# Layer 0 of a two-layer block: TensorE's waits on zero, and on values that it has waited for before, are left out

### What is the reference?

```python
h = _layernorm(x) * (1 + ca) + sa
q, k, v, u = split(h @ Wqkvu.T + bqkvu)           # 16 heads of 8
q, k = _lrpe(silu(q)), _lrpe(silu(k))             # t*cos, t*sin of theta * position
out = (q @ k^T) @ v                               # as q @ (k^T @ v)
x = x + ga * ((u * layernorm(out)) @ Wout.T + bout)
h = _layernorm(x) * (1 + cb) + sb
top_v, top_i = top_k(h @ Wg + bg, 2)              # 8 experts
expert_label = one_hot(top_i, 8).sum(axis=1)
seq = cumsum(expert_label, axis=0) * expert_label # place in the expert's queue
valid = (seq > 0) & (seq <= 1280)
# tokens go to their slots, the experts (silu(h W1) * (h W2)) W3 run on them
...
# layer 1: cosformer attention (16 heads of 64) and a mixture of 16 routed and 2 shared experts
```

### What was edited?

Five of TensorE's methods change. The wait on `l0_H2` stays in `uses_projected` for the groups in which its value is above zero, and goes from `queries_projected`, which follows it. `squares_summed` waits on `r0_cp` for groups 2 to 6 only. For the last two groups `input_rows` no longer waits on `l0_ks`, `l0_vb` and `l0_uq`, and `queues_tensor` no longer on `l0_ve`; the wait on `l0_H2` in `input_rows` moves up by three. No matmul, buffer or order of work changes.

```diff
     def uses_projected(self, a):
         pe.wait_ge(S["l0_ks"], a + 1)
-        pe.wait_ge(S["l0_H2"], max(0, a - 2))
+        if a > 2:
+            pe.wait_ge(S["l0_H2"], a - 2)
         pe.matmul(bank[1], self.W0[:, 3 * D:4 * D], self.hT[:], start=True, stop=True).then_inc(S["l0_uqmm"], 1)
 
     def queries_projected(self, a):
         pe.wait_ge(S["l0_vb"], a + 1)
-        pe.wait_ge(S["l0_H2"], max(0, a - 2))
         pe.matmul(bank[2], self.W0[:, 0:D], self.hT[:], start=True, stop=True).then_inc(S["l0_uqmm"], 1)
...
     def squares_summed(self, g):
         pe.wait_ge(S["l0_sq"], g + 1)
         pe.wait_ge(S["l0_ve"], g)
-        pe.wait_ge(S["r0_cp"], min(max(0, g - 1), NGRP - 3))
+        if 1 < g < NGRP - 1:
+            pe.wait_ge(S["r0_cp"], g - 1)
...
     def input_rows(self, c):
         pe.wait_ge(S["l0_h2T"], c + 1)
-        pe.wait_ge(S["l0_ks"], min(NGRP, c + 4))
-        pe.wait_ge(S["l0_vb"], min(NGRP, c + 4))
-        pe.wait_ge(S["l0_uq"], 2 * min(NGRP, c + 3))
         pe.wait_ge(S["l0_H2"], c)
+        if c < NGRP - 2:
+            pe.wait_ge(S["l0_ks"], min(NGRP, c + 4))
+            pe.wait_ge(S["l0_vb"], min(NGRP, c + 4))
+            pe.wait_ge(S["l0_uq"], 2 * min(NGRP, c + 3))
...
     def queues_tensor(self, c):
         pe.wait_ge(S["r0_label"], c + 1)
-        pe.wait_ge(S["l0_ve"], c + 2 if c < NGRP - 3 else NGRP)
+        if c < NGRP - 2:
+            pe.wait_ge(S["l0_ve"], c + 2 if c < NGRP - 3 else NGRP)
```

### What did one profiled run look like?

The page is one execution under the profiler, slowest core; times in us unless marked ns, Lnnn a source line. Parts: engine busy times, 40 slices in busy tenths (PEclk is TensorE's granted clock), DMA queues, the critical chain, the costliest instruction groups (busy, mean ns, idle before and its releaser), DMA issues.

```text
span 867.9 us, 32361 instructions
## 1 busy us (share of the span) xinstructions
PE 799.9 (92%) x13678; PEld 696.0 (80%) x13678; DVE 607.4 (70%) x1775; ACT 434.8 (50%) x944; POOL 393.4 (45%) x399
## 2 busy tenths in 40 slices
PE   6999984479998799999999999999999999999998
PEld 5777763379998578888888888888888887878887
DVE  7887776285653776666577786777776778758865
ACT  6555522254433564656547566556474644523322
POOL 4348666604545374464644744646643533310000
PEclk9999986579999999999999999999999999999999
DMA  9814100154421200000010000200000000028761
GB/s 280 268 45 178 33 26 13 23 165 132 121 87 61 82 26 3 3 28 3 3 52 4 28 3 4 52 4 4 4 3 3 5 3 3 3 58 157 147 130 39
DMA packets 67903, 49.65 MB, mean 57 GB/s; under 512 B 5297, under 2 KB 62784, under 8 KB 67376
## 3 DMA queue, kind: packets, MB, share of 16 engines
q1 hardware_dynamic: 64288, 42.41, 18.3%
q0 software_dynamic: 3328, 5.16, 1.8%
q10 hardware_dynamic: 144, 0.02, 0.0%
HBM read 33.20 MB, written 16.10 MB: 57 GB/s over the span
## 4 chain that ended last, share of the span: by engine, by line
PE 70%; issue 15%; DVE 9%; ACT 2%; DMA 2%; SPq 1%; POOL 1%; another core or an unknown queue 0%; DVEq 0%; ACTq 0%; POOLq 0%
PE psum L1548 10%; PE psum L1704 7%; PE psum L1653 6%; PE psum L1678 6%; PE psum L1232 6%; PE psum L2336 5%; PE psum L1615 4%; PE psum L1583 4%; PE psum L2354 4%; PE psum L1595 3%; PE psum L1693 3%; PE psum L1267 3%; PE psum L1566 3%; DMA sb_e_x<-disp 1%; DMA sb_x<-in_x 1%
## 5 line engine op out<-in xcount | busy, mean ns | idle before, releaser
L2235 POOL TENSOR_TENSOR sb_a_qr<-sb_h,sb_a_csq 128x512 f32<-128x512 f32 x64 | 81.3, 1292 | 104.3 <-PE psum L1678 100.4
L1548 PE MATMUL psum<-sb_wkv,sb_a_hs 128*128 128x512 f32 x384 | 122.1, 426 | 1.3 <-ACT sb_a_hs L2024 0.7
L2235 POOL TENSOR_TENSOR sb_a_qr<-sb_a_qp,sb_a_csq 128x512 f32<-128x512 f32 (+1 forms) x64 | 72.2, 1148 | 103.9 <-PE psum L1678 103.9
L1832 ACT ACTIVATE sb_a_vr<-sb_a_va,sb_consts 128x520 f32<-128x520 f32 x128 | 86.7, 728 | 14.7 <-DVE sb_a_va L2094 14.4
L307 POOL DMA_INDIRECT disp<-sb_h,sb_slot x64 | 66.5, 1040 | 32.3 <-issue 16.9
L1548 PEld LDWEIGHTS psum<-sb_wkv,sb_a_hs 128*128 128x128 f32 x384 | 63.6, 190 | 13.5 <-issue 1.1
L1171 POOL DMA_INDIRECT chosen<-sb_m_h3t,sb_e_row x40 | 39.2, 980 | 73.7 <-ACTq L1346 55.0
L1653 PE MATMUL psum<-sb_a_mid,sb_a_qr 64*64 64x65 f32 x2048 | 71.1, 218 | 0.3 <-issue 0.3
L1232 PE MATMUL psum<-sb_e_xt,sb_e_ws 128*128 128x320 f32 x384 | 63.7, 324 | 7.7 <-issue 4.6
L1678 PE MATMUL psum<-sb_a_vr,sb_a_kb 64*64 64x130 f32 x1920 | 70.1, 272 | 0.0
L1232 PEld LDWEIGHTS psum<-sb_e_xt,sb_e_ws 128*128 128x128 f32 x384 | 59.4, 197 | 9.8 <-issue 5.0
(11 more groups left out here) (288 smaller groups left out, 1984.2 us busy)
## 6 DMA issues: line engine op xcount, KB each, us to landing
sb_h<-turned SPq DMA_DIRECT2D x32, 256.0 KB, 5.5
sb_e_w<-in_w SPq DMA_DIRECT2D x24, 256.0 KB
chosen<-sb_empty SPq DMA_DIRECT2D x8, 512.0 KB, 6.0
sb_a_g<-chosen SPq DMA_DIRECT2D x12, 256.0 KB, 3.0
disp<-sb_empty SPq DMA_DIRECT2D x4, 650.0 KB, 10.3
sb_e_x<-disp SPq DMA_DIRECT2D x7, 325.0 KB
sb_a_wo<-in_wo SPq DMA_DIRECT2D x4, 512.0 KB, 4.9
out<-sb_x SPq DMA_DIRECT2D x7, 256.0 KB, 4.2
```

The costliest lines, as they stand in the source:

```text
L1548: ins = pe.matmul(self.values_bank(i) if kv else self.bank[0], hs[:, part, at:at + P], self.Wkv[ws][:, h, w], start=(k == 0), stop=(k == 2))
L1832: ins = act.activation(self.Vr[i % 2][:, :, k, :], self.Va[i % 3][:], ACT.Copy, scale=self.c[("cos1", "sin1")[k]][:, n:n + 1])
L2235: ins = g.tensor_tensor(self.Qr[i % 2][:, k, :, t], qp, rows(self.csQ[:, k, c * P + t.start:(c + 1) * P], PH), ALU.mult)
```

### What were the times without the change?

| what | value |
| --- | --- |
| median of 3 runs (lowest to highest) | 872.13 us (869.89 to 875.98) |
| the profiled execution: its own time / its span | 869.26 us / 867.9 us |
| TensorE (PE) busy | 799.9 us, 92% |
| VectorE (DVE) busy | 607.4 us, 70% |
| ScalarE (ACT) busy | 434.8 us, 50% |
| GpSimd (POOL) busy | 393.4 us, 45% |
| mean granted TensorE clock | 0.965 |
| start of the last of the 64 dispatches of layer 0 | 168.04 us |
| landing of the first expert's tokens ends TensorE's longest wait | 7.2 us long, line 1193 |

### What was expected?

TensorE was taken to bound layer 0's middle, the routing chain with its dispatches its end. Gaps of 0.05 and 0.06 us and some ten skipped waits gave about 0.3 us gain: 871.8 us forecast, range 868.5 to 874.5 us.

### Faster or slower?

Change in run time: +0.31%.

The changed kernel takes 874.07 us (median of 42 runs, 869.56 to 879.75), the kernel before 871.85 us (42 runs, 865.36 to 878.52). The ratio is 1.0031, with a 95% interval of 1.0019 to 1.0042: slower by 0.3%. The profiled execution of the changed kernel took 873.66 us, its span is 872.3 us.

A forecast was written before the change was run, and what follows sets the result against it.

The forecast's parts named there:

- The step that failed: TensorE in layer 0: only already satisfied waits go, no work moves, so the gain is at most the time stepping over them.
- 0.05 us as the price of all five: End of layer 0, from ScalarE's h_t to line 524: the five waits in front cost at most 0.05 us together.
- 0.02 us on a skipped wait at the start of the layer: Start of layer 0: some ten skipped waits on the path, estimated from the gaps at 0.02 us each.
- The 0.3 us that were forecast as gain: Layer 0: gaps of 0.05 and 0.06 us plus some ten skipped waits, about 0.3 us, 0.03% of the kernel.
- The rival that was named: TensorE's clock halves sooner; 13.72 us of matmuls from 103 to 118 us take up to twice as long; slower by over 1%: 3%.

### Why was the prediction wrong?

The time of 874.07 us lies in the range that was given (868.5 to 874.5 us), but it lies there because the range was as wide as the spread of single runs. A gain too small to be seen was forecast, and the kernel is slower by 0.31%, with a 95% interval of 0.19 to 0.42%.

**The main cause.** TensorE's program is fetched in blocks of 256 instructions, each while TensorE works on the block before, and in no trace did a block's first instruction start less than 2.18 us after its fetch had started. Where TensorE is through with a block before that, because the block ran fast or because the fetch started late, it stops at the border between the two. With 16 instructions fewer in layer 0, other places of layer 1 became the first of a block. Stops of over 0.4 us at such places sum to 8.9 us there instead of 5.5, and layer 1's attention takes 400.5 us instead of 395.8. What grew are the stops behind a fetch that started 4.0 to 4.5 us after TensorE had entered the block before: 4.4 us instead of 1.1. The stops at blocks that were merely used up fast (in 2.2 to 2.9 us) sum to 4.4 us in both.

With 16 idle instructions put back at layer 0's end, and all the waits still out, that stretch took 395.6 us again, without a late stop, and the kernel 870.95 us against 870.43. With 240 added to the kernel before, which has all its waits, the blocks of layer 1 lie as in the changed kernel; two of its four late fetches were late there too, and the stretch took 399.3 us. With 32 added, the stops sum to 22.9 us, all at blocks used up fast; the stretch took 413.0 us and the kernel got 1.7% slower. So the place of the blocks changes what this stretch takes, by up to 17 us. Why the fetches that cost the change its time started late is not known; no other transfer was moving in the 3 us ahead of them.

**The step that failed** is the first one: "The change takes no work away and moves none. It only removes waits that are already satisfied", from which the prediction went on to "the most that it can return is the time its queue spends on stepping over them". It treated an instruction as something that costs only where it stands. In fact it moved the place in the fetched blocks of every TensorE instruction after it, some 26,000 of the 27,886 by the full sixteen, and layer 1's attention, which the diff does not touch, got 4.7 us longer. No way in which that matters was among the ones named.

**The waits themselves** were judged rightly in the result: they cost nothing that can be seen. The gap from the ready input of the seventh group's router projection to its matmul was 0.05 us with five waits and 0.05 us with two. But the prediction took 0.05 us as the price of all five behind that input. The trace of before has four of them in two instructions at 135.01 and 135.46 us, passed while the matmuls ahead were running; only the wait for the input itself, which ended at 136.74 us, rides on the first weight load. So the gap could not show their price. Where such instructions stood in a row with nothing to wait for, they started 0.11 us apart; the prediction had put 0.02 us on a skipped wait at the start of the layer. The 0.3 us that were forecast as gain can't be seen: layer 1's attention started at 303.9, 304.4, 307.0 and 306.3 us in the four traces without the waits and at 304.5, 306.4 and 301.3 us in three with them, and the spread of either set is larger than what was looked for.

**The rival that was named**, a TensorE clock that falls one stretch sooner, for up to 885.8 us, didn't happen: the granted clock from 103 to 118 us is 1.00 in both traces, its mean over the kernel 0.965 in both, and it is 1.00 in layer 1's attention, where the time was lost.

**What does not close.** The two traces of the change lose 4.7 and 4.2 us in layer 1's attention against the one trace of before, whose execution (869.26 us) was 2.6 us faster than its median; the medians of 42 runs differ by 2.2 us. Of the 4.7 us the stops explain 3.4; less its stops the stretch takes 390.1 to 392.1 us in eight traces, for a reason that was not looked for. With the 16 instructions ahead of the first matmul, which puts layer 1's blocks where they were before, the stretch took 398.5 us in the one trace there is: two fetches started 3.0 and 3.7 us later than with the same 16 at layer 0's end (one of them beside a transfer on another queue). The kernel took 873.33 us against 871.89, with an interval of the ratio from 0.9985 to 1.0038, which leaves open whether the loss was gone. So single traces vary by 1 to 3 us for other reasons than the place of the blocks, and how much of the 2.2 us an average over many traces would put down to each is open. That fewer instructions in the path of layer 0 gave some of it back is possible and was not shown.

### What carries over to other kernels?

In an unrolled program that is bound by TensorE, as this one is, adding or removing instructions shifts all the later code against the blocks of 256 in which it is fetched; 32 idle instructions added far ahead moved this kernel by 1.7%. Look in the dense stages for waits of about 1 us that the profile gives to "issue" in the middle of a run of like matmuls; compare such a change with a version that has the same number of instructions (a few idle waits where TensorE is idle make up the difference), over several traces of each, before the gain or loss is put down to what the change was about. And allow for it that a clean-up of a few instructions far from the critical path can cost more than it saves.

### What did the runs show of the hardware that was not expected?

- In all eight traces, of this kernel and of versions with instructions added, the first instruction of a block of 256 never started less than 2.18 us after the packet of its fetch had started. The 70 stops of over 0.4 us at such a place in layer 1's attention end 2.20 to 2.93 us after it. The fetch itself starts within 1.7 us of TensorE's entering the block before in 88% of 616 blocks of layer 1, and up to 5 us after in the others.
- The Trainium skill, page "Advanced Engine Details and Errata", section "ISA Cache", gives lines of 256 instructions and says there are "Only 2 cache lines". The traces fit with this: the next block's fetch starts about when TensorE enters the current one. 56 of the 70 stops end a block whose instructions had taken 2.2 to 3.3 us, the other 14 follow a fetch that started 2.6 to 5.0 us after TensorE had entered the block before. 31 blocks were used up as fast without such a stop, most of them with a fetch that had started by 0.2 us after the entry, so the pace alone does not decide it.
- A transfer on another queue goes with a late fetch; that it is the cause was not tried. Of one block of layer 1 the fetch started 0.4 to 1.1 us after TensorE had entered the block before in the four traces where a transfer of 1,056 packets came later, and 2.0 to 3.4 us after in the four where 470 to 890 of its packets had started in the 3 us ahead. Other fetches were 4 us late with no such packet near.
- Idle instructions that only wait on a value long reached start 0.11 us apart in a row: sixteen at the end of layer 0 started between 162.20 and 163.82 us, and 190 elsewhere filled some 21 us. In the stretch where 50 of them stood, TensorE was idle for 12.50 us; ScalarE's copy that the next matmuls need ended only at 166.64 us there (162.16 before), and the last thirty or so went by more slowly. Why was not tried.
